# A bidirectional GRU scan over an image: the n gate's input product in the scan, the projection in 128x64 tiles

## The chip, the cores and the metric

The kernel runs on one Trainium2 chip, on 8 cores, each with its own image of a batch of 8; the cores don't exchange anything. The metric is device time of the slowest core in microseconds, lower is better. TensorE (PE) multiplies matrices, VectorE (DVE), ScalarE (ACT) and GpSimd (POOL) work elementwise, SyncE (SP) starts transfers. Each engine runs its own program in order and they meet at semaphores.

## The reference

The input is x, 8 x 192 x 128 x 128, float32. It is group-normalized (32 groups of 6 channels) and scanned in four directions (right, left, down, up) by the same small GRU with 64 channels; the mean of the four outputs is added to x.

```python
seq = xs.reshape(b * A, T, c) @ Wi.T + bi            # 192 -> 64 channels
x_gates = seq @ W_ih.T + b_ih                        # input parts of r, z, n
# for each of T = 128 steps, h starting at 0:
hg = h @ W_hh.T + b_hh
r = sigmoid(xr + hr)
z = sigmoid(xz + hz)
n = tanh(xn + r * hn)
h = (1.0 - z) * n + z * h
# then
out = hs @ Wo.T + bo                                 # 64 -> 192, four directions, mean, + x
```

## The kernel before, in words

Everything of one image stays on the core. The 128 partitions hold two directions at a time: 64 channels of the one that runs forward in one half, 64 of the one that runs backward in the other (LOW and HIGH, L55). Two chains, c = 0 and c = 1, hold the columns' and the rows' directions; each step handles 128 sequences, the free dimension N.

**Loading and statistics.** x is loaded in pieces (L225 to L232). VectorE takes bn_stats of each 512-pixel tile (L597), then small operations give one factor for each channel (L606 to L627). TensorE keeps itself occupied with filler products (keep_busy, L376). VectorE scales the projection's weights (L632 to L637), from which also the composed weights for the n gate's input product come (L363: Wi times W_in, 64 of the 128 output channels).

**Projection** (L412 to L431). There are 32 tiles of 512 pixels, taken as 16 pairs (one tile for each direction). Each tile of output has 128 channels: 64 of seq and 64 of xn, the n gate's input product. Its low product takes 128 input rows (low_part, L398), its high product 64 input rows (high_part, L404), each in two slabs of 256 pixels. Four PSUM banks rotate. ScalarE moves seq out (L304) and VectorE moves xn out (L650), 64 partitions by 512 each, both for every tile.

**Scan** (L526 on). 128 steps, two chains, so 256 half steps of one chain at one step, written A and B here where two neighbours are told apart. For each one:
- TensorE: x_r, x_z (input products of r and z, L453 and L468), b_n (bias of n's recurrent part, L461), v_r and u_r (the recurrent part of r, as W(v) - W(u), L490 and L495), h_n and h_z (recurrent parts of n and z, L504 and L511). Each is two 64x64 products: input products and b_n go from one half of the partitions to the other (off-diagonal tiles), recurrent ones stay in their half (diagonal tiles).
- ScalarE: gate_r (L318), write_br (the bias of r for the next step, L298), gate_z (L325, writes z in place over its pre-activation in PSUM), gate_n (L329).
- VectorE, in this order: t1 = r * hn (make_t1, L660, into PSUM), t2 = xn + t1 (make_t2, L666), v = z * h (make_v, L671), u = (z - 1) * n (make_u, L676). The new h is v - u.
- GpSimd: h = v - u (L271) and its addition to the sum over directions (L277).

x_z of a chain waits until u has read z (L470), because z lies in the bank that x_z writes. The order on TensorE in a half step is u_r, x_r of the other chain, h_n, b_n of the other, h_z, x_z of the other, v_r of the other (L529 to L538).

**Final stage.** The sum goes through the output weights (L559), VectorE adds bias and x (L691), and the results are stored.

Of the kernel before, what the change touches and what calls it, by code (L numbers as in the profile page):

```python
# [5 lines left out]
P = 128  # L6
D = 64
# [19 lines left out]
def gru_scan_2d_kernel(nc: bass.Bass, x, weights, prologue_weights, out):  # L27
# [29 lines left out]
    MARKED_AT = 6  # L57
    STATS = 20
# [6 lines left out]
    with ctx:  # L65
# [10 lines left out]
        xn = sb("xn", [P, HALF])  # L76
        hsum = sb("hsum", [P, HALF])
        wts = sb("wts", [P, w_size])
        scaled_low = sb("scaled_low", [P, P])
        scaled_high = sb("scaled_high", [P, 2, P])  # L80
# [7 lines left out]
        bxn = sb("bxn", [P, 1])  # L88
# [5 lines left out]
        r = sb("r", [P, 2, N])  # L94
        n_gate = sb("n_gate", [P, 2, N])
# [32 lines left out]
        z = [z_ps[c][:, 0:N] for c in range(2)]  # L128
# [3 lines left out]
        comp_ps = bank[1]  # L132
# [14 lines left out]
        zero_ready = sem("zero_ready")  # L147
        projected = sem("projected")
# [94 lines left out]
        def _(pool):  # L243
            pool.memset(minus_half[:, :], -0.5).then_inc(minus_half_ready, 1)
            pool.memset(scaled_high[:, :, :], 0.0).then_inc(zero_ready, 1)
# [18 lines left out]
            pool.wait_ge(stat_pe, 5)  # L264
# [24 lines left out]
        def _(act):  # L289
# [12 lines left out]
            for m in range(TILES):  # L302
                act.wait_ge(projected, m + 1)
                act.activation(tile_of(seq, m // 2)[HALVES[1 - m % 2]], proj_ps[m % 4][LOW, :], ACT.Identity,  # L304
                               bias=bseq[LOW, 0:1]).then_inc(seq_by_act, 1)
                if m == MARKED_AT + 4:
# [51 lines left out]
        def _(pe):  # L358
# [3 lines left out]
            for k, name in enumerate(("wi_low_rows", "wi_high_rows")):  # L362
                ins = pe.matmul(comp_ps[:, k * D:(k + 1) * D], prologue_weight(name)[LOW, :], weight("w_in")[LOW, :],  # L363
                                start=k == 0, stop=True, skip_group_check=True)
            ins.then_inc(stat_pe, 1)

# [31 lines left out]
            def low_part(m, k):  # L398
                pair, back = m // 2, m % 2
                to = slab_of(proj_ps[m % 4], k).rearrange("p (b i j) -> p b i j", i=2, j=2)  # L400
# [3 lines left out]
            def high_part(m, k):  # L404
                pair, back = m // 2, m % 2
                lanes = HALVES[back]
                to = slab_of(proj_ps[m % 4], k).rearrange("p (b i j) -> p b i j", i=2, j=2)
                return pe.matmul(to, scaled_high[lanes, back, :],  # L408
# [3 lines left out]
            for pair in range(PAIRS):  # L412
                m = 2 * pair
# [357 lines left out]
```

## Time and profile before

| | us |
|---|---|
| median of 3 runs | 488.27 (487.42 to 502.11) |
| profiled execution, device time | 485.54 |
| its span on the slowest core (core 5) | 483.7 |
| spans of the 8 cores | 474.7 to 483.7 |
| loading, to | about 59 |
| statistics, to | about 69 |
| projection, to | about 122 |
| scan, to | about 436 |
| final stage, to | the end |

A timeline row reads: start in us from the span's start, length in us, engine and line, operation, output <- inputs, tile or shape, how many instructions are merged in it, and in brackets how long the engine had been idle before and who released it. A matmul in float32 is two instructions. Matmuls are pipelined: their recorded length is longer than the distance at which they follow each other.

### The profile page before, as it was taken

The numbers are of one execution on the slowest core, as the hardware profiler recorded it, in microseconds if no ns is written. First come the engines' busy times: TensorE is split into PE (matmuls) and PEld (weight loads), VectorE is DVE, ScalarE is ACT, GpSimd is POOL, SyncE is SP. The second block draws the span as 40 slices with busy tenths as digits, with TensorE's granted clock in tenths as the row PEclk, the third lists the DMA queues.
The fourth block names the chain that finished last, engine by engine and source line by source line (L and its number), as shares of the span: only waits on it lengthen the run. The fifth ranks groups of instructions, "written<-read, shape, count | busy, mean of one in ns | idle before, by whom it ended". The sixth has DMA issues, their size and how long they took to land.

```text
span 483.7 us, 18648 instructions; the slowest of 8 cores (474.7 to 483.7 us)
## 1 busy us (share of the span) xinstructions
PE 409.1 (85%) x7744; PEld 287.5 (59%) x7744; DVE 355.8 (74%) x1180; ACT 277.9 (57%) x1059; POOL 233.7 (48%) x524
## 2 busy tenths in 40 slices
PE   0000599999899999999999989999999999998992
PEld 0000586666766666666666666666666666665551
DVE  0556825444788888888888878888888888885993
ACT  1000004444788888888888778888888888870000
POOL 0000005000477777777777767777777777761000
PEclk9999979999899999999999999999999999998997
DMA  7999500000000000000000000000000000003998
GB/s 192 227 228 280 210 1 0 1 0 1 2 4 3 5 3 3 4 3 5 4 3 3 3 3 4 3 5 3 3 4 3 5 4 3 3 3 118 329 331 266
DMA packets 9764, 27.50 MB, mean 57 GB/s; under 512 B 1360, under 2 KB 1360, under 8 KB 8400
## 3 DMA queue, kind: packets, MB, share of 16 engines
q1 hardware_dynamic: 5808, 18.88, 14.1%
q10 hardware_dynamic: 3872, 7.45, 4.8%
q8 instruction: 60, 0.98, 0.8%
q14 instruction: 24, 0.20, 0.1%
HBM read 13.73 MB, written 12.58 MB: 54 GB/s over the span
## 4 chain that ended last, share of the span: by engine, by line
DVE 44%; PE 21%; ACT 15%; DMA 9%; issue 6%; SPq 2%; DVEq 0%; POOL 0%
DVE bank L660 16%; DVE bank L666 16%; ACT n_gate L329 15%; DVE u L676 10%; DMA x_low<-x 9%; PE bank L559 7%; PE bank L401 7%; PE bank L408 4%; PE bank L379 2%; SPq L232 1%; SPq L228 1%; DVE hsum L597 1%; PE bank L458 0%; DVE xn L650 0%; DVE x_low L691 0%
## 5 line engine op out<-in xcount | busy, mean ns | idle before, releaser
L271 POOL TENSOR_TENSOR h<-v,u 128x128 f32<-128x128 f32 x256 | 116.9, 457 | 132.6 <-DVE u L676 132.6
L486 PE MATMUL bank<-h,wts 64*64 64x128 f32 x2024 | 165.8, 282 | 0.0
L475 PE MATMUL bank<-seq,wts 64*64 64x128 f32 x1024 | 115.2, 299 | 7.0 <-DVE u L676 1.4
L486 PEld LDWEIGHTS bank<-h,wts 64*64 64x64 f32 x2024 | 104.8, 132 | 27.2
L277 POOL TENSOR_TENSOR hsum<-hsum,h 128x128 f32<-128x128 f32 x256 | 118.2, 462 | 0.1
L465 PE MATMUL bank<-bias_ones,bias_row 64*64 64x128 f32 x1024 | 112.2, 295 | 0.0
L486 PE MATMUL bank<-v,wts 64*64 64x128 f32 x1012 | 110.7, 296 | 0.0
L458 PE MATMUL bank<-seq,wts 64*64 64x128 f32 x1024 | 101.8, 274 | 1.8 <-DVE xn L650 1.8
L676 DVE SCALAR_TENSOR_TENSOR u<-bank,n_gate 128x128 f32<-128x128 f32 x256 | 74.5, 291 | 38.5 <-ACT n_gate L329 35.2
L329 ACT ACTIVATE n_gate<-bank 128x128 f32<-128x128 f32 x256 | 71.1, 278 | 48.9 <-DVE bank L666 48.9
L480 PE MATMUL bank<-u,wr_minus 64*64 64x128 f32 x1012 | 97.7, 270 | 0.0
L475 PEld LDWEIGHTS bank<-seq,wts 64*64 64x64 f32 x1024 | 50.9, 132 | 67.5 <-DVE u L676 67.4
L325 ACT ACTIVATE bank<-bank,bz 128x128 f32<-128x128 f32 x256 | 84.4, 330 | 0.7 <-PE bank L486 0.7
L666 DVE TENSOR_TENSOR bank<-xn,bank 128x128 f32<-128x128 f32 x256 | 75.8, 296 | 8.9
L660 DVE TENSOR_TENSOR bank<-bank,r 128x128 f32<-128x128 f32 x256 | 76.7, 300 | 3.9 <-ACT r L318 2.8
L304 ACT ACTIVATE seq<-bank,bseq 64x512 f32<-64x512 f32 x32 | 21.8, 682 | 96.7 <-DVE bxn L644 70.5
L298 ACT ACTIVATE bank<-br 128x128 f32<-128x128 f32 x256 | 71.8, 281 | 8.0
L671 DVE TENSOR_TENSOR v<-bank,h 128x128 f32<-128x128 f32 x255 | 72.2, 283 | 0.2 <-ACT bank L325 0.2
L318 ACT ACTIVATE r<-bank 128x128 f32<-128x128 f32 x256 | 69.6, 272 | 2.1 <-PE bank L458 1.0
L458 PEld LDWEIGHTS bank<-seq,wts 64*64 64x64 f32 x1024 | 65.3, 132 | 2.3 <-ACT seq L304 2.2
L480 PEld LDWEIGHTS bank<-u,wr_minus 64*64 64x64 f32 x1012 | 63.4, 134 | 0.0
L465 PEld LDWEIGHTS bank<-bias_ones,bias_row 64*64 64x64 f32 x1024 | 51.2, 132 | 0.0
(68 smaller groups left out, 337.9 us busy)
## 6 DMA issues: line engine op xcount, KB each, us to landing
x_low<-x SPq DMA_DIRECT2D x6, 1024.0 KB, 34.4
x_high<-x SPq DMA_DIRECT2D x8, 512.0 KB, 24.9
out<-x_low SPq DMA_DIRECT2D x16, 256.0 KB, 4.2
out<-x_low ACTq DMA_DIRECT2D x16, 256.0 KB, 3.9
out<-x_high SPq DMA_DIRECT2D x16, 128.0 KB, 3.7
out<-x_high ACTq DMA_DIRECT2D x16, 128.0 KB, 4.0
x_low<-x SPq DMA_DIRECT2D x3, 512.0 KB, 13.7
hsum<-prologue_weights ACTq DMA_DIRECT2D x1, 576.0 KB, 8.6
```

The lines of the kernel that those rows point to most:

```text
L271: pool.tensor_tensor(h[:, c, t % 2, :], v[:, c, :], u[:, c, :], ALU.subtract).then_inc(h_made_or_added, 1)
L277: pool.tensor_tensor(px, px, lanes_of(h[:, c, t % 2, :], c), ALU.add).then_inc(h_made_or_added, 1)
L325: act.activation(z[c], z_ps[c][:, 0:N], ACT.Sigmoid, bias=bz[:, 0:1]).then_inc(z_ready[c], 1)
L329: act.activation(n_gate[:, c, :], t_ps[c][:, 0:N], ACT.Tanh).then_inc(n_ready[c], 1)
L458: pe.matmul(lanes_of(r_ps[c][:, 0:N], c)[there], wx[here, 0, here], line_of(seq, c, t)[here], start=False, stop=False, skip_group_check=Tr ...
L465: pe.matmul(hn_ps[c][there, 0:N], bias_row[here, :], bias_ones[here, :], start=True, stop=False, skip_group_check=True).then_inc(n_has_bia ...
L475: pe.matmul(lanes_of(z_ps[c][:, 0:N], c)[there], wx[here, 1, here], line_of(seq, c, t)[here], start=True, stop=False, skip_group_check=Tru ...
L480: last = pe.matmul(ps[lanes, 0:N], weights[lanes], what[lanes], start=False, stop=True, skip_group_check=True)
L486: last = pe.matmul(ps[lanes, 0:N], wh[lanes, gate, lanes], what[lanes], start=False, stop=True, skip_group_check=True)
L660: dve.tensor_tensor(t_ps[c][:, 0:N], hn_ps[c][:, 0:N], r[:, c, :], ALU.mult).then_inc(t1_ready[c], 1)
L666: dve.tensor_tensor(t1, line_of(xn, c, t), t1, ALU.add).then_inc(t2_ready[c], 1)
L676: dve.scalar_tensor_tensor(out=u[:, c, :], in0=z[c], scalar=1.0, in1=n_gate[:, c, :], op0=ALU.subtract, op1=ALU.mult).then_inc(u_ready[c], 1)
```

## The change

The n gate's input product is no longer composed into the projection. The projection computes only seq, 64 output channels, so that the two directions of a pair write the two halves of one PSUM bank; two pairs are taken together, all low products ahead of all high ones. seq of a pair leaves with one 128x512 instruction, on ScalarE for even pairs and on VectorE for odd ones. In the scan, x_n (two 64x64 products of W_in and seq) is made for each half step in the second part of hn's bank. t1 goes to SBUF, and t2 adds x_n, the n gate's input bias (a [128, 1] scalar) and t1 in one instruction. z is no longer in place but in the other chain's t bank, so x_z waits for z_ready in place of u_ready. The order on TensorE in a half step becomes u_r, x_r, x_z, h_n, x_n, b_n, h_z, v_r.

```diff
-        z = [z_ps[c][:, 0:N] for c in range(2)]
+        z = [t_ps[1 - c][:, N:2 * N] for c in range(2)]
...
-            for m in range(TILES):
-                act.wait_ge(projected, m + 1)
-                act.activation(tile_of(seq, m // 2)[HALVES[1 - m % 2]], proj_ps[m % 4][LOW, :], ACT.Identity,
-                               bias=bseq[LOW, 0:1]).then_inc(seq_by_act, 1)
+            for pair in range(0, PAIRS, 2):
+                for back in range(2):
+                    act.wait_ge(projected_half[back], pair + 1)
+                act.activation(tile_of(seq, pair), proj_ps[pair % 4][:, :], ACT.Identity,
+                               bias=bseq[:, 0:1]).then_inc(seq_by_act, 1)
...
+            def low_part(pair, back, k):
+                to = slab_of(proj_ps[pair % 4], k).rearrange("p (b i j) -> p b i j", i=2, j=2)[HALVES[1 - back]]
                 pe.matmul(to, scaled_low[:, :], natural(x_low, TILES - 1 - pair if back else pair, k, back),
                           start=k == 0, stop=False, skip_group_check=True)
...
+            for first in range(0, PAIRS, 2):
+                if first >= 4:
+
+                    pe.wait_ge(seq_by_act, first // 2 - 1)
+                    pe.wait_ge(seq_by_dve, first // 2 - 1)
...
+                for pair in (first, first + 1):
+                    for k in range(2):
+                        for back in range(2):
+                            low_part(pair, back, k)
...
+                for pair in (first, first + 1):
+                    for k in range(2):
+                        for back in range(2):
+                            last = high_part(pair, back, k)
+                            if k == 1:
+                                last.then_inc(projected_half[back], 1)
...
-
-                    pe.wait_ge(stat_dve, 19)
-                    pe.matmul(comp_ps[HIGH, P:P + 1], weight("w_in")[LOW, :], bseq[LOW, 0:1], start=True, stop=True,
-                              skip_group_check=True).then_inc(stat_pe, 1)
...
+            def x_n(t, c):
+                if t > 0:
+                    pe.wait_ge(t2_ready[c], t)
+                for here, there in (HALVES, HALVES[::-1]):
+                    pe.matmul(lanes_of(hn_ps[c][:, N:2 * N], c)[there], weight("w_in")[here, :],
+                              line_of(seq, c, t)[here], start=True, stop=True, skip_group_check=True)
+
+            def b_n(t, c):
+                for k, (here, there) in enumerate((HALVES, HALVES[::-1])):
+                    if k == 1:
+
+                        pe.wait_ge(r_has_x[c], 2 * (t + 1))
+                    pe.matmul(hn_ps[c][there, 0:N], bias_row[here, :], bias_ones[here, :], start=False, stop=False,
+                              skip_group_check=True).then_inc(n_has_bias[c], 1)
+
+            def x_z(t, c):
+                if t > 0:
+                    pe.wait_ge(z_ready[c], t)
                 for k, (here, there) in enumerate((HALVES, HALVES[::-1])):
                     if k == 1 and t > 0:
 
                         pe.wait_ge(n_has_bias[1 - c], 2 * (t + c))
...
                     u_r(t, c)
                     if then < T:
                         x_r(then, other)
+                        x_z(then, other)
                     h_n(t, c)
                     if then < T:
+                        x_n(then, other)
                         b_n(then, other)
                     h_z(t, c)
                     if then < T:
-                        x_z(then, other)
                         v_r(then, other)
...
-            for m in range(TILES):
-                dve.wait_ge(projected, m + 1)
-                dve.tensor_scalar(tile_of(xn, m // 2)[HALVES[m % 2]], proj_ps[m % 4][HIGH, :], bxn[HIGH, 0:1], None,
+            for pair in range(1, PAIRS, 2):
+                for back in range(2):
+                    dve.wait_ge(projected_half[back], pair + 1)
+                dve.tensor_scalar(tile_of(seq, pair), proj_ps[pair % 4][:, :], bseq[:, 0:1], None,
                                   ALU.add).then_inc(seq_by_dve, 1)
 
             def make_t1(t, c):
 
+                dve.wait_ge(r_ready[c], t + 1)
                 if t == 0:
                     dve.wait_ge(n_has_bias[c], 2)
                 else:
                     dve.wait_ge(pre_n[c], t)
-                dve.wait_ge(r_ready[c], t + 1)
-                dve.tensor_tensor(t_ps[c][:, 0:N], hn_ps[c][:, 0:N], r[:, c, :], ALU.mult).then_inc(t1_ready[c], 1)
+                dve.tensor_tensor(t1_sb[:, c, :], hn_ps[c][:, 0:N], r[:, c, :], ALU.mult).then_inc(t1_ready[c], 1)
 
             def make_t2(t, c):
 
                 dve.wait_ge(t1_ready[c], t + 1)
-                t1 = lanes_of(t_ps[c][:, 0:N], c)
-                dve.tensor_tensor(t1, line_of(xn, c, t), t1, ALU.add).then_inc(t2_ready[c], 1)
+                dve.scalar_tensor_tensor(out=t_ps[c][:, 0:N], in0=hn_ps[c][:, N:2 * N], scalar=b_ih[:, 2:3],
+                                         in1=t1_sb[:, c, :], op0=ALU.add, op1=ALU.add).then_inc(t2_ready[c], 1)
```

## Rows read from the trace of the kernel before

**Rows 1.** Chain of work that ended last, shares of the span by line
```profile
DVE bank L660 16%; DVE bank L666 16%; ACT n_gate L329 15%; DVE u L676 10%; DMA x_low<-x 9%; PE bank L559 7%; PE bank L401 7%; PE bank L408 4%; PE bank L379 2%; SPq L232 1%; SPq L228 1%; DVE hsum L597 1%; PE bank L458 0%; DVE xn L650 0%; DVE
```

**Rows 2.** Busy us (xinstructions) of PE, PEld, DVE, ACT, POOL; PEclk, DMA, GB/s
```profile
69.00:122.30 53.30, 51.22 (x270) 34.88 (x269) 24.50 (x34) 22.18 (x34) 6.92 (x1) 1.00 0.00 1
128.00:278.00 150.00, 146.60 (x3460) 103.41 (x3458) 126.67 (x495) 122.35 (x495) 108.37 (x248) 1.00 0.01 3
```

**Rows 3.** Chain in order of time, one half step of the scan
```profile
249.84 0.19 DVE u L676
...
250.08 0.31 DVE bank L660
...
250.41 0.31 DVE bank L666
...
250.75 0.29 ACT n_gate L329
...
251.06 0.19 DVE u L676
```

**Rows 4.** Timeline of the projection: before it, one pair, its end
```profile
65.07 4.10 PE L379 MATMUL bank<-wts 128*128 128x128 f32 x18
...
76.28 2.08 PE L401 MATMUL bank<-x_low,scaled_low 128*128 128x256 f32 x8
...
78.29 1.18 PE L408 MATMUL bank<-x_high,scaled_high 64*128 64x256 f32 x8
...
79.39 2.08 PE L401 MATMUL bank<-x_low,scaled_low 128*128 128x256 f32 x8
...
120.46 1.54 DVE L650 TENSOR_SCALAR xn<-bank,bxn 64x512 f32<-64x512 f32 x2 [1.57 <-PE bank L408]
```

**Rows 5.** Timeline of the scan, one half step from 251.06
```profile
251.40 0.33 PE L475 MATMUL bank<-seq,wts 64*64 64x128 f32 x2
...
251.42 0.33 PE L486 MATMUL bank<-v,wts 64*64 64x128 f32 x2
251.43 0.45 POOL L271 TENSOR_TENSOR h<-v,u 128x128 f32<-128x128 f32 x1 [0.33 <-DVE u L676]
251.44 0.33 ACT L325 ACTIVATE bank<-bank,bz 128x128 f32<-128x128 f32 x1
...
251.57 0.28 PE L475 MATMUL bank<-seq,wts 64*64 64x128 f32 x2
...
251.80 0.27 PE L480 MATMUL bank<-u,wr_minus 64*64 64x128 f32 x1
...
251.83 0.28 DVE L671 TENSOR_TENSOR v<-bank,h 128x128 f32<-128x128 f32 x1
...
251.94 0.33 PE L486 MATMUL bank<-h,wts 64*64 64x128 f32 x2
...
252.20 0.39 PE L486 MATMUL bank<-h,wts 64*64 64x128 f32 x4
```

**Rows 6.** Groups by line: count | busy us, mean ns of one | idle before
```profile
L660 DVE TENSOR_TENSOR bank<-bank,r 128x128 f32<-128x128 f32 x256 | 76.7, 300 | 3.9 <-ACT r L318 2.8 <-issue 0.6 <-PE bank L486 0.5
L666 DVE TENSOR_TENSOR bank<-xn,bank 128x128 f32<-128x128 f32 x256 | 75.8, 296 | 8.9
L676 DVE SCALAR_TENSOR_TENSOR u<-bank,n_gate 128x128 f32<-128x128 f32 x256 | 74.5, 291 | 38.5 <-ACT n_gate L329 35.2
...
L671 DVE TENSOR_TENSOR v<-bank,h 128x128 f32<-128x128 f32 x255 | 72.2, 283 | 0.2 <-ACT bank L325 0.2
...
L691 DVE SCALAR_TENSOR_TENSOR x_low<-bank,wts,x_low 128x512 f32<-128x512 f32 x32 | 22.5, 746 | 5.9 <-PE bank L559 4.6
...
L597 DVE BATCH_NORM_STATS2 hsum<-x_low 128x6 f32<-128x512 f32 x32 | 19.6, 680 | 6.7 <-DMA x_low<-x 6.7
...
L635 DVE TENSOR_SCALAR scaled_high<-hsum,sm 64x64 f32<-64x64 f32 x2 | 0.5, 244 | 0.0
...
L585 DVE TENSOR_SCALAR wr_minus<-wts 64x64 f32<-64x64 f32 x2 | 0.4, 206 | 0.0
```

More of the change, by code:

```diff
@@ L94, in gru_scan_2d_kernel @@
         r = sb("r", [P, 2, N])
+        t1_sb = sb("t1_sb", [P, 2, N])
         n_gate = sb("n_gate", [P, 2, N])
@@ L146, in gru_scan_2d_kernel @@
         stat_root = sem("stat_root")
-        zero_ready = sem("zero_ready")
-        projected = sem("projected")
+        projected_half = [sem(f"projected_half{back}") for back in range(2)]
         seq_by_act = sem("seq_by_act")
@@ L359, in _ @@
             pe.wait_ge(w_loaded, 32)
[L362 to L365, printed above, removed]
             def over_groups(to, what):
@@ L406, in high_part @@
                 lanes = HALVES[back]
[L407 to L408 removed]
+                return pe.matmul(to, scaled_high[lanes, :],
                                  natural(x_high, PAIRS - 1 - pair if back else pair, k, back)[lanes], start=False,
                                  stop=True, skip_group_check=True)
[L412 to L434 removed]
@@ L453, in x_r @@
                 pe.wait_ge(br_written[c], t + 1)
+                for here, there in (HALVES, HALVES[::-1]):
+                    pe.matmul(lanes_of(r_ps[c][:, 0:N], c)[there], wx[here, 0, here], line_of(seq, c, t)[here],
+                              start=False, stop=False, skip_group_check=True).then_inc(r_has_x[c], 1)
+            def x_n(t, c):
+                if t > 0:
+                    pe.wait_ge(t2_ready[c], t)
+                for here, there in (HALVES, HALVES[::-1]):
+                    pe.matmul(lanes_of(hn_ps[c][:, N:2 * N], c)[there], weight("w_in")[here, :],
[9 more added lines that the diff above has]
+                    pe.wait_ge(z_ready[c], t)
                 for k, (here, there) in enumerate((HALVES, HALVES[::-1])):
@@ L457, in x_r @@
                         pe.wait_ge(n_has_bias[1 - c], 2 * (t + c))
-                    pe.matmul(lanes_of(r_ps[c][:, 0:N], c)[there], wx[here, 0, here], line_of(seq, c, t)[here],
-                              start=False, stop=False, skip_group_check=True).then_inc(r_has_x[c], 1)
-            def b_n(t, c):
-                if t > 0:
-                    pe.wait_ge(t1_ready[c], t)
-                for here, there in (HALVES, HALVES[::-1]):
-                    pe.matmul(hn_ps[c][there, 0:N], bias_row[here, :], bias_ones[here, :], start=True, stop=False,
-                              skip_group_check=True).then_inc(n_has_bias[c], 1)
-            def x_z(t, c):
-                if t > 0:
-                    pe.wait_ge(u_ready[c], t)
-                for k, (here, there) in enumerate((HALVES, HALVES[::-1])):
-                    if k == 1:
-                        pe.wait_ge(r_has_x[c], 2 * (t + 1))
                     pe.matmul(lanes_of(z_ps[c][:, 0:N], c)[there], wx[here, 1, here], line_of(seq, c, t)[here],
@@ L513, in h_z @@
                 of_gate(z_ps[c], 1, h_before(t, c)).then_inc(pre_z[c], 1)
-            pe.wait_ge(seq_by_act, TILES)
+            pe.wait_ge(seq_by_act, PAIRS // 2)
             pe.wait_ge(bias_step, 4)
-            pe.wait_ge(seq_by_dve, TILES)
+            pe.wait_ge(seq_by_dve, PAIRS // 2)
             for c in range(2):
                 x_r(0, c)
+                x_n(0, c)
                 b_n(0, c)
@@ L522, in _ @@
             x_r(1, 0)
+            x_n(1, 0)
             b_n(1, 0)
```

64 lines of the change are left out of this document (19 added, 45 removed).

## Prediction

> **What bounds the kernel now.** I read the spans of the cores first (the two dies at the same clock), then the chain that ended last, which by line names t1 (L660), t2 (L666), the n gate (L329) and u (L676), then x loading, then the final products and the projection's two products (L401, L408) [rows 1]. The busy times by stage come next [rows 2]: in the projection TensorE is busy 51.2 of 53.3 us, and VectorE and ScalarE under half of it; in the scan all are busy much of the time, so busy shares don't say what binds there. The chain of one half step does [rows 3]: u starts at 249.84, t1 at 250.08, t2 at 250.41, the n gate at 250.75, the next u at 251.06. That is 0.24 + 0.33 + 0.34 + 0.31 = 1.22 us (1.21 over many), 256 times. Three of the four are VectorE's, in its program order, and TensorE isn't in the chain. The reader should see that a half step costs what t1, t2, n and u cost one behind another; TensorE's products count only if they come so late that t1, z or r slips.
>
> **The projection.** Before, a pair of tiles takes 4 low products (128 rows, 128 output channels) one behind another and 4 high products (64 rows) two at a time. The low part takes 78.29 - 76.28 = 2.01 us, the high part 79.39 - 78.29 = 1.10 [rows 4]. Twice the products in line cost 0.91 more, so four in line (or eight two at a time; each product is two instructions) cost 0.90 and each part pays about 0.20 once. After, a low product has 64 output channels, and the forward and backward ones go to different halves of the output. If two such tiles run side by side, a group of two pairs has 8 low products two at a time (1.81 + 0.20 = 2.01) and 8 high ones two at a time (2.01): 4.02 against 2 x 3.11 = 6.22. Eight groups: 8 x 2.20 = 17.6 us less.
> Do they run side by side? The trace has no 128x64 tile. It has 64x64 tiles that share their 64 input rows and differ in output half: x_z at 251.40 and v_r at 251.42, which between them use all four quarters [rows 5], with different moving data. The two low products are the same situation with both row halves joined. Bounds: 17.6, or nothing (rival 2). I take 17.6.
> Evacuation: one 128x512 instruction for each pair in place of four 64x512 ones, alternately on ScalarE and VectorE. It had slack before and has more now. Only the last counts: VectorE ran two in 1.54 us from 120.46, ahead of the scan's first product [rows 4]; after, one follows the last product, so 0.8 us less. The smaller scaling work gains nothing, because the first low product waits behind TensorE's 18 filler instructions, which run until 69.17 [rows 4]. The one product of the n bias with its waits goes too; it is worth something between nothing and one high part (1.1 us), and I take nothing. Projection in all: -18.4 us.
>
> **The scan, VectorE.** t1 is written to SBUF instead of PSUM. v is the same operation with the same kinds of inputs and an SBUF output: 283 ns against 300 [rows 6]. So -17 ns.
> t2 becomes a scalar_tensor_tensor with a per-partition scalar, inputs from PSUM and SBUF, output in PSUM. Built up from v: 283, +8 for the three-operand form (u 291), +17 for the PSUM output (t1 against v), plus what reading the [128,1] scalar costs. No row has that alone. From above: the final pass (L691) is u's form with such a scalar over 512 columns, 746 ns. VectorE's slope is the 384 more columns at, as an estimate from bn_stats (680 ns at 512) against v (283 at 128), (680 - 283)/384 = 1.03 ns, so u at 512 would be 291 + 384 x 1.034 = 688, which leaves 58. From below: tensor_scalar over 64x64 takes 244 ns with the scalar and 206 with an immediate, 38 [rows 6]. I take 50, nearer to L691, which is the form in question. So t2 = 358 ns against 296, +62. It waits for t1, so nothing hides it. If the scalar were read ahead during that wait, t2 would be +12.
> Sum for a half step: -17 + 62 = +45 ns (+33 to +53 by the bounds of the scalar, -5 if it is hidden). 256 x 45 = +11.5 us (8.4 to 13.6, or -1.3). t1's two waits only change places; both are past when VectorE comes to them.
>
> **The scan, TensorE.** I walk one half step with u(A) starting at 0 (251.06) and a period of 1.255. Before, x_z and v_r start at 0.34 with u's arrival and u_r and x_r follow, last at 0.74; h_n waits for POOL's h (0.37 to 0.83) and starts at 0.88; h_z's last four start at 1.14 [rows 5]. After:
> - u_r and x_r(B) at 0.34, last start about 0.51. r is ready to run 0.2 us earlier, but ScalarE reaches it only behind n(B). This gains nothing.
> - x_z(B) now waits for z(B), 0.38 + 0.33 + 0.04 = 0.75 [rows 5]. Behind it in TensorE's order stand h_n(A), x_n, b_n and h_z(A); h_n(A) needs POOL's h at 0.88 anyway, so 0.13 is spare. If that cover went, each 0.1 beyond it would move t1 once 0.1 more is used up.
> - x_n(B), new, four instructions, waits for t2(B), 0.55 + 0.36 + 0.04 = 0.95. h_z(A) is queued behind it, but follows h_n on its own tiles at about 1.1, so it is hidden. b_n follows x_n in the same tiles and ends near 1.6, in the next half step's idle part.
> - v_r(B) moves ahead of u: it needs v (0.77 + 0.28 + 0.04, a little later with the longer t2) and runs behind h_z at about 1.35 to 1.5, before u_r at 1.255 + 0.34 = 1.59.
> The off-diagonal tiles then hold 4 products in place of 3, 4 x 0.22 = 0.9 us (two rounds each, at half of a 256-column instruction's 0.225 us) of 1.255: room. z's new place lets x_z go before u is read; that is off the chain. The net of TensorE is 0; bounds are a gain of nothing (it isn't in the chain) and rival 3.
>
> **Sum.** -18.4 + 11.5 = -6.9 us. The profiled execution was 485.5 us (span 483.7), so 478.6 in its terms; the median shown, 488.3, is 2.7 above it, so about 481.4. The prologue, loads and final stage are untouched.
>
> **Rivals.**
> 1. The scalar costs nothing behind t1's wait: -18.4 - 1.3 = -19.7, 468.6. For: the wait leaves time to fetch it. Against: the scalar forms' durations are longer though their starts had waits too.
> 2. Column tiles do not run side by side: low products stay at 0.225 us for each instruction, the projection gains only the last evacuation (0.8), and the scan pays its 11.5: 499.0, slower. Against: rows 5.
> 3. The other side by one mechanism: h_z(A) is held behind b_n(B), because TensorE starts products in program order over all tiles. Then x_z, x_n and b_n (six rounds of 0.11, the last starting 0.55 after x_z) stand ahead of h_z's second round (0.11) and its end (0.28), then z (0.05 later, 0.33 + 0.05 long), which releases the next x_z: 0.55 + 0.11 + 0.28 + 0.05 + 0.38 = 1.37 for a half step. 256 x (1.37 - 1.21) = +41, less 18.4: 511. It decides once the loop exceeds 1.21 + 18.4/256 = 1.28. Against it: v_r's first products start at 251.42, before x_z's second ones at 251.57, which precede them in the program [rows 5]. The Trainium skill, "TensorE: Matmul & The Clock Gate", Part 3, section "The mechanism", says that matmuls start and end in strict program order; by that rule this rival would hold and 511 follow, and the two rows of this trace speak against it.
> 4. VectorE's new t2, with two operands in SBUF (t1 and the scalar), is held by POOL's h. That runs 251.43 to 251.89 and t2 falls inside it, at 0.55. Held to 0.83, t2 starts 0.28 late in each half step: 72 us more, 553. v and t2 before, each with one SBUF input, ran beside POOL at constant durations, so the rows neither bear it out nor exclude it. The Trainium skill, "SBUF — State Buffer", section "Who interferes with whom", says that a VectorE instruction with two SBUF inputs contends with a GpSimd one that reads SBUF; whether a scalar counts as an input no row here shows.
>
> **How the numbers follow.** Forecast 0.63, rival 1 0.12, rival 2 0.07, rival 3 0.12 (mild forms, z or h_n late by some 10 ns, among it), rival 4 0.06. The likeliest case's own range is 477 to 486: the scalar's bounds give 478.3 to 483.5, the bias product up to 1.1 us less, and I allow 2 us more for small TensorE delays. 8 in 10 needs rivals 1 and 2 beside it: 467 to 500. A measurement of this kernel can tell about 2% from no change, 478.5 and 498.0. The forecast falls under 478.5 in a quarter of its cases (0.16), which with rival 1 makes faster 0.28; the rest of it is within (0.47, and 0.03 of rival 2 and of mild rival 3); slower 0.22.
>
> **What would show it.** Right: the projection stage near 34 us with low parts of 2.0 for two pairs; t1 near 283 ns and t2 near 358; chain still t1, t2, n, u with 1.25 a half step; no idle on VectorE before v or t1. Wrong: t2 near 308 (rival 1); low parts of 3.8 for two pairs (rival 2); TensorE in the chain, VectorE waiting for z or h_n, half steps of 1.37 (rival 3); t2 starting with POOL's end or lasting 0.6 (rival 4).

## The result, and the profile after

The changed kernel takes 518.15 us (516.01 to 521.53), against 487.85 us (486.6 to 502.11) for the kernel before: ratio 1.066, interval 1.061 to 1.071. It is slower by 30 us, and lies outside the predicted range (467 to 500). The 502.11 belongs to a slower state that an execution of any of these kernels can fall into; ratios here go by the other executions. Its profiled execution took 516.0 us, with a span of 514.1 on core 6.

First the page of the kernel after: span, busy times, and the chain that ended last, by engine and by line.

```profile
span 514.1 us, 20636 instructions; the slowest of 8 cores (503.9 to 514.1 us)
PE 389.9 (76%) x8762; PEld 293.8 (57%) x8762; DVE 385.4 (75%) x1151; ACT 280.9 (55%) x1035; POOL 233.0 (45%) x523
...
PE 64%; ACT 17%; issue 3%; DVE 1%; DVEq 0%; POOL 0%
PE bank L466 21%; PE bank L477 20%; ACT bank L321 17%; PE bank L448 8%; PE bank L553 7%; PE bank L391 3%; PE bank L397 3%; PE bank L441 0%; DVE x_low L679 0%; PE bank L370 0%; PE bank L456 0%; DVE seq L638 0%; DVEq L64 0%; PE bank L434 0%; ACT h_turned L330 0%
```

Before, t1, t2, n and u on VectorE and ScalarE made up the chain [rows 1]. Now VectorE has 1% of it. In its place stand x_z (L466), the recurrent products (L477), z's Sigmoid (L321) and x_n (L448). TensorE leads the chain, yet it is busy for 76% of the span, where it was 85% before: it is not full, it waits.

The windows of the kernel after for the projection and for 150 us of the scan, with the columns of [rows 2]:

```profile
69.00:100.00 31.00, 31.00 (x254) 16.73 (x252) 5.41 (x8) 5.18 (x9) 6.92 (x1) 1.00 0.00 1
130.00:280.00 150.00, 127.50 (x3386) 100.81 (x3379) 128.79 (x423) 112.76 (x423) 92.80 (x212) 1.00 0.01 3
```

GpSimd has two instructions in a half step, so 212 of them are 106 half steps of 1.415 us. In 150 us of the kernel before it was 248, so 124 of 1.21 us [rows 2]. That is 256 x 0.205 = +52 us. TensorE's granted clock is 1.00 in both, so the clock has no part in it.

The timeline of the projection of the kernel after:

```profile
68.36 2.03 PE L391 MATMUL bank<-x_low,scaled_low 128*64 128x256 f32 x16
...
77.47 2.04 PE L391 MATMUL bank<-x_low,scaled_low 128*64 128x256 f32 x16
...
79.44 2.03 PE L397 MATMUL bank<-x_high,scaled_high 64*64 64x256 f32 x16
...
81.40 2.03 PE L391 MATMUL bank<-x_low,scaled_low 128*64 128x256 f32 x16
...
101.23 0.75 DVE L638 TENSOR_SCALAR seq<-bank,bseq 128x512 f32<-128x512 f32 x1 [3.17 <-PE bank L397]
...
102.24 0.44 PE L441 MATMUL bank<-seq,wts 64*64 64x128 f32 x4 [1.16 <-DVE seq L638]
```

Two pairs take 1.97 us for their low products and 1.96 for their high ones (77.47, 79.44, 81.40). From the first low product to the scan's first product it is 33.9 us, against 53.3 before: -19.4 us, where 18.4 was predicted. The window of 150 us gives the scan a little too much. From the first u to the last the scan takes 311.9 us before (124.19 to 436.11) and 363.0 after (104.34 to 467.30), so +51.0, and its first u comes 19.9 us sooner. Together that is +31 us, and the two spans differ by +30.4. The whole loss is in the scan.

The costliest groups of the kernel after, from its page (count | busy us, mean ns | idle before, releaser):

```profile
L466 PE MATMUL bank<-seq,wts 64*64 64x128 f32 x1024 | 114.1, 297 | 53.4 <-ACT bank L321 53.0
L321 ACT ACTIVATE bank<-bank,bz 128x128 f32<-128x128 f32 x256 | 87.6, 342 | 79.8 <-PE bank L477 79.6
...
L653 DVE SCALAR_TENSOR_TENSOR bank<-bank,wts,t_sb 128x128 f32<-128x128 f32 x256 | 91.9, 359 | 9.2
...
L648 DVE TENSOR_TENSOR t_sb<-bank,r 128x128 f32<-128x128 f32 x256 | 74.7, 292 | 27.3 <-PE bank L477 2.3
```

t2 takes 359 ns (358 predicted) and t1 292 (283). What the forecast did not have are the two waits that point at each other: x_z waits for z, and z waits for a product of L477. One half step of the chain in order of time shows their loop:

```profile
249.73 0.35 ACT bank L321
250.08 0.04 issue
250.12 0.33 PE bank L466 x2
...
250.57 0.11 PE bank L448 x2
...
250.80 0.33 PE bank L477 x2
251.13 0.02 issue
251.15 0.35 ACT bank L321
```

From z to z it is 1.42 us. The timeline of the kernel after for the same half step, with TensorE's products in it:

```profile
250.12 0.33 PE L466 MATMUL bank<-seq,wts 64*64 64x128 f32 x2 [0.21 <-ACT bank L321]
...
250.41 0.28 PE L448 MATMUL bank<-seq,wts 64*64 64x128 f32 x2
...
250.58 0.28 PE L477 MATMUL bank<-h,wts 64*64 64x128 f32 x2
...
250.64 0.27 PE L456 MATMUL bank<-bias_ones,bias_row 64*64 64x128 f32 x2
...
250.75 0.27 PE L456 MATMUL bank<-bias_ones,bias_row 64*64 64x128 f32 x2
...
251.15 0.34 ACT L321 ACTIVATE bank<-bank,bz 128x128 f32<-128x128 f32 x1 [0.32 <-PE bank L477]
```

z(A) needs h_z(A), whose last products start at 250.58. It starts 0.57 us after them, and 0.40 us after the last of b_n (250.75), which stands ahead of h_z in TensorE's program and which z doesn't need. The profile names L477 as releaser; that line is h_z's and v_r's alike, and v_r's last product starts at 250.80. Which product lets z go is what the first runs ask.

The trace also holds the moments at which semaphores were raised (medians over the scan). In the kernel after, h_z's semaphore goes up 0.54 us behind the start of h_z's last product, and always 0.06 us behind the last one of b_n. In the kernel before it goes up 0.29 us behind the same start. So h_z's end is signalled a quarter of a microsecond late, directly behind that of a product which it doesn't need.

### The profile page after: what moved, and what is told of

The parts are those of the page before. It is cut to its first block, busy times and chain, and to the rows that moved or that the text cites. A ratio compares the mean times of both kernels' runs of the same rounds, so it can differ in the third digit from the quotient of the medians.

```text
span 514.1 us, 20636 instructions; the slowest of 8 cores (503.9 to 514.1 us)
## 1 busy us (share of the span) xinstructions
PE 389.9 (76%) x8762; PEld 293.8 (57%) x8762; DVE 385.4 (75%) x1151; ACT 280.9 (55%) x1035; POOL 233.0 (45%) x523
## 4 chain that ended last, share of the span: by engine, by line
PE 64%; ACT 17%; issue 3%; DVE 1%; DVEq 0%; POOL 0%
PE bank L466 21%; PE bank L477 20%; ACT bank L321 17%; PE bank L448 8%; PE bank L553 7%; PE bank L391 3%; PE bank L397 3%; PE bank L441 0%; DVE x_low L679 0%; PE bank L370 0%; PE bank L456 0%; DVE seq L638 0%; DVEq L64 0%; PE bank L434 0%; ACT h_turned L330 0%
## 5 line engine op out<-in xcount | busy, mean ns | idle before, releaser
L477 PE MATMUL bank<-h,wts 64*64 64x128 f32 x2024 | 181.5, 295 | 0.0
L466 PE MATMUL bank<-seq,wts 64*64 64x128 f32 x1024 | 114.1, 297 | 53.4 <-ACT bank L321 53.0
L321 ACT ACTIVATE bank<-bank,bz 128x128 f32<-128x128 f32 x256 | 87.6, 342 | 79.8 <-PE bank L477 79.6
L466 PEld LDWEIGHTS bank<-seq,wts 64*64 64x64 f32 x1024 | 50.6, 131 | 115.8 <-ACT bank L321 115.8
L441 PE MATMUL bank<-seq,wts 64*64 64x128 f32 x1024 | 113.8, 297 | 1.2 <-DVE seq L638 1.2
L448 PE MATMUL bank<-seq,wts 64*64 64x128 f32 x1024 | 101.1, 272 | 0.0
L653 DVE SCALAR_TENSOR_TENSOR bank<-bank,wts,t_sb 128x128 f32<-128x128 f32 x256 | 91.9, 359 | 9.2
L477 PEld LDWEIGHTS bank<-h,wts 64*64 64x64 f32 x2024 | 98.4, 131 | 0.2 <-POOL h L266 0.2
L456 PE MATMUL bank<-bias_ones,bias_row 64*64 64x128 f32 x1024 | 98.6, 268 | 0.0
L477 PE MATMUL bank<-v,wts 64*64 64x128 f32 x1012 | 97.4, 269 | 0.0
L648 DVE TENSOR_TENSOR t_sb<-bank,r 128x128 f32<-128x128 f32 x256 | 74.7, 292 | 27.3 <-PE bank L477 2.3
L659 DVE TENSOR_TENSOR v<-bank,h 128x128 f32<-128x128 f32 x255 | 74.4, 292 | 16.2
L293 ACT ACTIVATE bank<-br 128x128 f32<-128x128 f32 x256 | 72.1, 282 | 8.0
L456 PEld LDWEIGHTS bank<-bias_ones,bias_row 64*64 64x64 f32 x1024 | 65.3, 131 | 0.0
L448 PEld LDWEIGHTS bank<-seq,wts 64*64 64x64 f32 x1024 | 64.6, 131 | 0.2
```

Of the source, the lines that this page charges most:

```text
L321: act.activation(z[c], z_ps[c][:, 0:N], ACT.Sigmoid, bias=bz[:, 0:1]).then_inc(z_ready[c], 1)
L441: pe.matmul(lanes_of(r_ps[c][:, 0:N], c)[there], wx[here, 0, here], line_of(seq, c, t)[here], start=False, stop=False, skip_group_check=Tr ...
L448: pe.matmul(lanes_of(hn_ps[c][:, N:2 * N], c)[there], weight("w_in")[here, :], line_of(seq, c, t)[here], start=True, stop=True, skip_group ...
L456: pe.matmul(hn_ps[c][there, 0:N], bias_row[here, :], bias_ones[here, :], start=False, stop=False, skip_group_check=True).then_inc(n_has_bi ...
L466: pe.matmul(lanes_of(z_ps[c][:, 0:N], c)[there], wx[here, 1, here], line_of(seq, c, t)[here], start=True, stop=False, skip_group_check=Tru ...
L477: last = pe.matmul(ps[lanes, 0:N], wh[lanes, gate, lanes], what[lanes], start=False, stop=True, skip_group_check=True)
```

## The experiments

**1. Taking x_n and b_n out of z's way.** Four variants of the kernel after. In the first, z is in its own bank as before and x_z comes late, with the waits as before (cut short here); in the second only h_z's call moves.

```diff
 # e1_old_order: z in place, order u_r, x_r, h_n, x_n, b_n, h_z, x_z, v_r
-        z = [t_ps[1 - c][:, N:2 * N] for c in range(2)]
+        z = [z_ps[c][:, 0:N] for c in range(2)]
...
 # e2_hz_first
                     h_n(t, c)
+                    h_z(t, c)
                     if then < T:
                         x_n(then, other)
                         b_n(then, other)
-                    h_z(t, c)
```

> The changed kernel with only the order of the scan and the place of z put back: z lies in its own bank, x_z stands behind h_z and waits for u, the order is u_r, x_r, h_n, x_n, b_n, h_z, x_z, v_r. Theory A (the loop z, x_z, the products behind it, h_z, z sets the half step): the loop is cut, VectorE's chain binds again at about 1.255 us a half step, time 478 to 485. Theory B (the added product x_n and the longer t2 cost it whatever the order): half step stays near 1.42, time above 510. In between (485 to 505) a second loop takes over, to be read from the chain.

> The changed kernel with h_z moved ahead of x_n and b_n on TensorE; z's new place and x_z's early position stay. If z is released late because h_z's completion waits for the products ahead of it in the program (x_n, b_n), z starts about 0.2 us earlier after h_z and the half step falls from 1.42 to 1.25 to 1.30 (time 478 to 492). If the wait for z ahead of h_n is what costs, whatever stands between, nothing changes: 1.40 or more, above 512.

Measured: 471.68 us (470.85 to 472.52), ratio 0.971, interval 0.963 to 0.978; and 473.22 us (470.34 to 476.1), 0.974, 0.958 to 0.989. Both kernels keep the change but not the loop, and both are faster than the kernel before, the second by 1 to 4%. Both came out below the times that were expected of them (478 to 485, 478 to 492), since VectorE's chain was reckoned too long (below). The timeline of the second, around z:

```profile
250.68 0.28 PE L477 MATMUL bank<-h,wts 64*64 64x128 f32 x2
...
250.79 0.27 PE L477 MATMUL bank<-h,wts 64*64 64x128 f32 x1
...
250.93 0.28 ACT L293 ACTIVATE bank<-br 128x128 f32<-128x128 f32 x1
...
251.01 0.28 PE L477 MATMUL bank<-v,wts 64*64 64x128 f32 x2
...
251.15 0.32 ACT L321 ACTIVATE bank<-bank,bz 128x128 f32<-128x128 f32 x1
```

Here z starts 0.36 us behind h_z's own last product and only 0.14 behind v_r's, so v_r doesn't hold it. Nor does TensorE: h_z's semaphore goes up 0.29 us behind its last start, and ScalarE comes to z only 0.22 us behind the start of write_br (L293), without having stood idle. In the first, where b_n is ahead of h_z but the late x_z takes z's wait out of the loop, the timeline has

```profile
250.87 0.28 PE L477 MATMUL bank<-h,wts 64*64 64x128 f32 x2
...
250.95 0.28 PE L456 MATMUL bank<-bias_ones,bias_row 64*64 64x128 f32 x2
...
251.02 0.28 ACT L293 ACTIVATE bank<-br 128x128 f32<-128x128 f32 x1
...
251.21 0.33 PE L477 MATMUL bank<-v,wts 64*64 64x128 f32 x2
...
251.36 0.34 ACT L321 ACTIVATE bank<-bank,bz 128x128 f32<-128x128 f32 x1
```

z starts at 251.36, 0.41 behind b_n's last product, 0.49 behind h_z's and 0.34 behind write_br, so here it does wait, by 0.12 us. h_z's semaphore goes up 0.45 us behind its last start, 0.06 behind b_n's. Then x_n is doubled, and b_n alone is taken out of the way:

```diff
 # e5_two_xn
                         x_n(then, other)
+                        x_n(then, other)
...
 # e11_only_bn_behind
                         x_n(then, other)
-                        b_n(then, other)
                     h_z(t, c)
                     if then < T:
+                        b_n(then, other)
                         v_r(then, other)
```

> The changed kernel with x_n made twice (the second overwrites the first with the same values), both ahead of b_n and h_z. If TensorE reports a product as done only after those ahead of it in the program, z waits for two more rounds of 0.11 in each half step though h_z itself starts no later: half step 1.42 + 0.22 = 1.64, time 570 to 576, and z starts about 0.40 after b_n's last start. If only h_z's own end counts, the four tiles have room and nothing changes: 518.

> The kernel after with one line moved: b_n is called behind h_z, not ahead of it; x_n stays ahead. In the kernel after z starts 0.40 us after the last start of b_n and 0.57 after the last start of h_z, in the run with x_n twice 0.41 after b_n again, and where h_z stood ahead of both 0.36 after its own last product. Theory: z is let go when all that stands ahead of h_z in the program has ended, b_n last. With b_n behind, h_z and x_n end about together, z starts 0.2 earlier, the loop over z falls from 1.42 to about 1.2, below VectorE's, and the time is that of the run with both behind, 470 to 476 us. Rival: it is x_n ahead of h_z, which waits for h_n's bank or for line_of's columns, that holds z; then moving b_n alone gives little, 505 to 518 us.

Measured: 576.46 us (575.15 to 577.78), 1.187, and 473.24 us (471.76 to 474.83), 0.975, 0.970 to 0.980. The timeline of the kernel with x_n twice:

```profile
250.42 0.33 PE L466 MATMUL bank<-seq,wts 64*64 64x128 f32 x2 [0.25 <-ACT bank L321]
...
251.09 0.28 PE L477 MATMUL bank<-h,wts 64*64 64x128 f32 x2
...
251.25 0.28 PE L456 MATMUL bank<-bias_ones,bias_row 64*64 64x128 f32 x2
...
251.66 0.34 ACT L321 ACTIVATE bank<-bank,bz 128x128 f32<-128x128 f32 x1 [0.61 <-PE bank L477]
```

One more x_n (two pairs of instructions, 0.11 us apart) makes the loop 0.22 us longer, 1.64, and again z starts 0.41 behind b_n's last product and h_z's semaphore goes up 0.06 behind b_n's. The time is just above that of the first theory (570 to 576). h_z itself started 0.22 later here too, which the theory had not said: it started with the second x_n, although its data and its own tiles were free. With b_n alone behind h_z, its semaphore goes up 0.29 us behind its last start again, z starts 0.35 after that start, and the time is that of both behind, as expected (470 to 476). So the order of two calls that share neither tile nor data with h_z is worth 45 us, and the last product ahead of h_z in the program is what holds z, not x_n as such.

**2. The kernel before with the new order.** Two forms, which differ in where t1 is written. In both, t1's two waits stay in their old order (first for h_n, then for r).

```diff
 # both: before, z in the other chain's bank, order u_r, x_r, x_z, h_n, b_n, h_z, v_r
 # e3_before_new_order
-                dve.tensor_tensor(t_ps[c][:, 0:N], hn_ps[c][:, 0:N], r[:, c, :], ALU.mult)
+                dve.tensor_tensor(t1_sb[:, c, :], hn_ps[c][:, 0:N], r[:, c, :], ALU.mult)
 # e8_new_order_t1_psum
+                dve.tensor_tensor(hn_ps[c][:, N:2 * N], hn_ps[c][:, 0:N], r[:, c, :], ALU.mult)
```

> The kernel before with only z's new place, t1 in SBUF and the new order (u_r, x_r, x_z, h_n, b_n, h_z, v_r); xn still comes from the projection, so there is no x_n and t2 has no scalar. Theory A (the loop through z): two rounds of 0.11 fewer stand in the loop than in the changed kernel, half step 1.18 to 1.30, so 480 to 510; with 1.20 exactly it shows that x_n is what makes the loop binding. Theory B (the new order is harmless): 1.195, 484.

> The kernel before with z's new place and the new order, and t1 in the unused half of hn's PSUM bank, so that t2 has one SBUF input again; no x_n, no scalar. If in the earlier run t2's two SBUF inputs caused all of the loss, t2 is back at 296 ns and the half step at 1.21 or a little less: 480 to 486. If the new order alone costs something, the half step is 1.24 or more and the chain goes through TensorE: above 492.

Measured: 516.96 us, 1.064 (1.057 to 1.071); and 487.21 us, 1.002 (0.999 to 1.005). The new order without x_n costs nothing: with b_n alone ahead, h_z's semaphore goes up 0.29 us behind its last start, as before. The second came out 1 us above the 480 to 486 of its first theory. The first was above both of its theories, and lost its 31 us elsewhere, as its groups over 150 us of the scan show:

```profile
L667 DVE TENSOR_TENSOR bank<-xn,t_sb 128x128 f32<-128x128 f32 x113 | 47.3, 418 | 3.9
...
L278 POOL TENSOR_TENSOR hsum<-hsum,h 128x128 f32<-128x128 f32 x113 | 58.1, 514 | 0.0
```

t2 with xn and t1 both in SBUF takes 418 ns in place of 296 [rows 6], between 299 where GpSimd is idle and 592, and GpSimd's addition goes from 462 to 514. This is the contention of rival 4, but between two tensors in SBUF; the scalar of the kernel after is no such input, since its t2 takes 358 to 360 ns in all 256 half steps, whether GpSimd runs or not.

**3. What t2's scalar costs.** The immediate in the first two kernels leaves the n gate's input bias out of the computation, so their output is not complete.

```diff
 # e4_old_order_immediate (on the first order above), e7_hz_first_immediate (on the second)
-                dve.scalar_tensor_tensor(out=t_ps[c][:, 0:N], in0=hn_ps[c][:, N:2 * N], scalar=b_ih[:, 2:3],
+                dve.scalar_tensor_tensor(out=t_ps[c][:, 0:N], in0=hn_ps[c][:, N:2 * N], scalar=0.0,
...
 # e10_bias_in_tanh (on the second), e12_after_bias_in_tanh (on the kernel after)
-                act.activation(n_gate[:, c, :], t_ps[c][:, 0:N], ACT.Tanh)
+                act.activation(n_gate[:, c, :], t_ps[c][:, 0:N], ACT.Tanh, bias=b_ih[:, 2:3])
 # and t2 a tensor_tensor of x_n and t1
```

> As e1, with an immediate 0 in place of the [128,1] scalar in t2, so the n gate's input bias is left out of the computation. My sum says the scalar costs 50 ns in each half step: t2 about 308 ns, half step 50 ns under that of e1, time 13 us under e1. If the scalar is hidden or free: same as e1.

> e2 (h_z ahead of x_n and b_n) with an immediate 0 for the scalar in t2; the n gate's input bias is left out. VectorE's chain would be 0.059 shorter: half step 1.18, 256 x 0.059 = 15 us under e2, 458. If TensorE's products bind first, as they did with the old order (466), it stays at 463 or more.

> The kernel after with h_z directly behind h_n, and the n gate's input bias given to ScalarE's Tanh as its bias instead of to VectorE's t2 as a scalar; t2 is then a plain addition of a PSUM and an SBUF operand. All of the output is computed. t2 should fall from 359 to about 300 ns, as where the scalar was an immediate 0. Two theories on ScalarE: its operations cost the same with a bias column (n stays at 278 ns), then the time is that of the run with the immediate, 464.5 us. Or the column costs what it seems to in z's Sigmoid (342 ns with a bias, PSUM to PSUM, against 272 for r's Sigmoid without one), then n goes to 340 ns, the chain t1, t2, n, u is as long as with the scalar in t2, and the time stays near 473 us. I hold the first to be likelier, 464 to 467.

> The kernel after, in its own order (x_n and b_n ahead of h_z), with the n gate's input bias moved from t2 to ScalarE's Tanh; all of the output is computed. t2 should go from 359 to 300 ns. If the loop z, x_z, x_n, b_n, h_z, z on TensorE sets the half step, t2 is not on it and the time stays at 516 to 519 us. If t2 with its scalar were what made the kernel slower, the time would fall by 7 to 15 us, to 503 to 511 us.

Measured: 466.54 us, 464.49 us, 478.94 us (477.63 to 482.05) and 519.46 us (516.37 to 522.56). t2 falls from 359 to 300 ns with the immediate, so the scalar is 59 ns. It brings 5 and 9 us, not the 13 and 15 that VectorE's sum gave (the second is as its alternative had it, 463 or more); another loop is nearly as long, which is taken up at the end of the next part. The last run came out as the first of its theories: on the kernel after a shorter t2 brings nothing, t2 is not in its loop. For the third, with the bias in Tanh, both theories were too cheap (464 to 467, and 473). Its group of the n gate over 150 us:

```profile
L325 ACT ACTIVATE n_gate<-bank,wts 128x128 f32<-128x128 f32 x118 | 43.3, 367 | 18.3 <-DVE bank L652 11.4
```

Tanh goes from 278 to 367 ns with a bias column, +89 ns on the chain, more than the 59 saved.

**4. Whether VectorE had slack before.** The repaired kernels run at 1.23 us in a half step where VectorE's predicted loop was 1.255.

```diff
 # e6_swapped_waits: before, t1 waits for r first, then for h_n
 # e9_before_scalar_t1 (e15_before_immediate_t1: scalar=0.0)
-                dve.tensor_tensor(t_ps[c][:, 0:N], hn_ps[c][:, 0:N], r[:, c, :], ALU.mult)
+                dve.scalar_tensor_tensor(out=t_ps[c][:, 0:N], in0=hn_ps[c][:, 0:N], scalar=zero[:, 0:1],
+                                         in1=r[:, c, :], op0=ALU.add, op1=ALU.mult)
```

> The kernel before with one edit: t1 waits for r first and for h_n second, as in the changed kernel. In the earlier runs of this study u to t1 was 0.21 in place of 0.24. If the order of the waits does that, 256 x 0.03 = 5 to 8 us less than before (478 to 481). If it was t1's SBUF output or another thing, no difference (485).

> The kernel before, whole, with t1 as a scalar_tensor_tensor that adds a column of zeros ahead of its product: t1 should go from 300 to about 359 ns, nothing else is changed. It asks what 59 ns on VectorE's path cost in the kernel before. Theory of the prediction, that VectorE's own program order (t1, t2, v, u, then the other chain's t1) is the loop, and every ns counts in every half step: 254 x 0.059 = 15 us, 502.8 us. Theory now, that the loop is that of one chain over two half steps (h_n, t1, t2, n, u, GpSimd's h, h_n), so that a ns counts in every second half step: 7.5 us, 495.3 us.

> The kernel before with t1 as a scalar_tensor_tensor that adds an immediate 0 ahead of its product; output in PSUM as before. If the scalar column alone is dear, t1 stays at 300 to 308 ns and the time within 2 us of the kernel before (t1's start 0.235 us behind u's). If the form with three operands is what costs, t1 takes 359 ns again and the time goes to 505 us.

Measured: 485.79 us, ratio 0.998 (0.994 to 1.001); 505.0 us (502.21 to 508.0), 1.040 (1.033 to 1.046); 485.79 us, 1.001 (0.997 to 1.005). The three-operand form is free, and swapping the waits alone doesn't change the time. The zero column costs 19 us. That is 4 more than the theory of VectorE's own order said (15), and the theory that a ns on VectorE counts in every second half step only (7.5) fell. The chain of that run:

```profile
250.07 0.37 DVE bank L662
...
251.11 0.19 DVE u L679
...
251.36 0.37 DVE bank L662
```

It is 1.29 us from t1 to t1: +0.06 for t1 itself, and t1 starts 0.25 us behind u's start where it was 0.24 [rows 3].

What the swapped waits do shows in the chain of that kernel, with t1 written to PSUM:

```profile
250.28 0.15 DVE u L676
...
250.49 0.30 DVE bank L660
...
251.45 0.22 DVE u L676
...
251.72 0.31 DVE bank L660
```

In 116 of 255 half steps t1 follows u by 0.21 us, nearer than in any half step of the kernel before (0.24 [rows 3]), in others by up to 0.27. The semaphores say why (medians). Before, r is the wait that stands second, and t1 starts 93 ns behind r's semaphore in every half step. With the waits swapped, h_n stands second, and t1 mostly starts 94 ns behind h_n's. So the swap frees t1 from r, and the loop over h_n takes over at once: the half step is 1.206 us against 1.211. The form of section 2 that writes t1 to SBUF and keeps the old order of the waits has u and t1 at

```profile
250.68 0.19 DVE u L677
...
250.92 0.30 DVE t_sb L661
```

These are 0.24 us apart, and again 93 ns behind r's semaphore, so writing to SBUF doesn't bring t1 nearer.

**5. The bias as a product, and t1 once more.** b_n and the input bias become one product of 256 columns for each half, ahead of x_n, with the rows of ones split so that row 0 of a half serves columns 0 to 127 and row 32 the rest.

```diff
 # e13_bias_in_product, on e2_hz_first: b_n ahead of x_n, t2 a tensor_tensor
-                    pe.matmul(hn_ps[c][there, 0:N], bias_row[here, :], bias_ones[here, :], start=False, stop=False,
+                    pe.matmul(hn_ps[c][there, 0:2 * N], bias_row[here, :], bias_ones[here, :], start=True, stop=False,
...
 # e14_scalar_t1_in_sbuf, on e13_bias_in_product
-                dve.tensor_tensor(t1_sb[:, c, :], hn_ps[c][:, 0:N], r[:, c, :], ALU.mult)
+                dve.scalar_tensor_tensor(out=t1_sb[:, c, :], in0=hn_ps[c][:, 0:N], scalar=zero[:, 0:1],
+                                         in1=r[:, c, :], op0=ALU.add, op1=ALU.mult)
```

> The kernel after with h_z directly behind h_n, and the n gate's input bias written by TensorE: b_n becomes one product of 256 columns for each half, with two rows of weights (the hidden bias for columns 0 to 127, the input bias for 128 to 255), ahead of x_n, which adds to it; t2 is a plain addition. All of the output is computed. It asks where the 59 ns of the scalar are cheapest. Theory: VectorE and the loop over h_n set the half step, TensorE has the room for 128 more columns in two of its four tiles (x_r, x_z, x_n and b_n start a pair every 0.11 us, ten pairs are 1.07 us of a half step of 1.20), so t2 falls to 300 ns and the time is that with the immediate, 464 to 467 us. Rival: the longer b_n holds back v_r or the next u_r, TensorE is then the bound at 1.25 us or more in a half step, and the time is 475 us or above, above the run with the scalar in t2 (473).

> The kernel whose n bias comes from a 256-column product (466.05 us), with t1 as a scalar_tensor_tensor that adds a column of zeros first; t1 is still written to SBUF. t1 should take about 355 ns in place of 292. In the kernel before the same edit cost 19 us, 0.075 us in a half step: 0.06 of duration and the rest from t1's start, 0.25 us behind u's start in place of 0.235 (0.20 to 0.21 where t1 is a tensor_tensor to SBUF and VectorE is the bound). If the late start belongs to the scalar column, VectorE's loop is 0.37 + 0.02 + 0.31 + 0.02 + 0.29 + 0.02 + 0.25 = 1.28 here too, and the time 484 us. If it belongs to t1's output in PSUM, the loop is 1.23, tied with the loop over h_n (1.20 and half of 0.06), and the time 472 to 475 us.

Measured: 466.05 us (464.97 to 466.84), ratio 0.959 (0.955 to 0.963); and 473.95 us (472.17 to 477.28), 0.978 (0.970 to 0.986). The first is the fastest complete kernel of the study, 20 us under the kernel before and 52 under the kernel after. Its theory was right (464 to 467): TensorE had room for the 128 columns more. In the second t1 takes 346 ns and the chain reads

```profile
250.63 0.14 DVE u L672
...
250.84 0.35 DVE t_sb L655
...
252.08 0.36 DVE t_sb L655
```

t1 starts 0.21 behind u. With the same scalar, the output in PSUM and the old order of the waits it was 0.25. The time fits the theory of the output in PSUM (472 to 475), but this run also waits for r first, and the two kernels compared in section 4 speak for the waits: PSUM with r first reaches 0.21, SBUF with h_n first stays at 0.24. In both kernels with the zero column t1 starts 109 ns behind the semaphore of the wait that stands second, 16 ns more than without it.

## Why the prediction was wrong, point by point

- **Projection, -18.4: right.** Measured -19.4, low products of two pairs 1.97 us (2.0 predicted), the stage 33.9 us (34). Products to different column tiles do run side by side, and rival 2 fell.
- **t1 and t2 alone: right.** 359 ns for t2 (358). The scalar was priced at 50, at most 58, from the final pass, and is 59. t1 is 9 ns longer than said in the kernel after. Rival 1 (a free scalar) and rival 4 (t2 held by GpSimd's h) fell.
- **VectorE's sum, +45 ns in a half step: the right sign, mis-sized.** The run with h_z first has 1.232 us against 1.212, +20 ns, and the two medians with the projection's 19.4 taken out (473.2 + 19.4 - 485.7 = 6.9 us) give 27. I looked for slack, and the run of the zero column says that there was none: 59 ns there cost 75. The term that the sum lacked is t1's start. It said that t1's two waits "only change places; both are past when VectorE comes to them". Before, r's semaphore goes up only 93 ns ahead of t1, and t1 starts at that distance in every half step; with r waited for first t1 starts 30 ns sooner behind u. From start to start the run with h_z first has -13 ns from t1 to t2, +63 from t2 to n, and -30 from u to t1: +20.
- **TensorE in the scan, 0: this step failed.** It said of h_z(A) that it "is queued behind it, but follows h_n on its own tiles at about 1.1, so it is hidden". It asked only for the place of the tiles, and as to the start of h_z it was so: in the kernel after h_z's products start 0.01 and 0.06 us from x_n's, and 0.12 behind h_n's last. But h_z's end is signalled behind b_n's, z is let go 0.40 us behind the start of the last b_n, and the loop z, x_z, x_n, b_n, z closes in 1.42 us, above VectorE's 1.23. The forecast of 1.255 us and an unchanged chain missed by this wait.
- **Rival 3 had the loop, by another link, and its price nearly right.** It had 1.37 us in a half step and 511 us; measured are 1.42 and 518. It let h_z start only behind b_n. That didn't happen; it is h_z's end that comes behind b_n's. From b_n's last start to z's this costs 0.40 us where the rival had 0.44, and from x_z's first start to b_n's last it is 0.63 in place of 0.55. That the two links cost nearly the same is luck. I gave it 0.12 because v_r's products start ahead of x_z's second ones [rows 5]. The rows were read rightly and meant the wrong thing: they are starts, while z waits for an end. The starts in the kernel after are out of order too (h_z at 250.58, ahead of b_n at 250.75), and z comes behind b_n all the same. The Trainium skill, "TensorE: Matmul & The Clock Gate", Part 3, section "The mechanism", has matmuls start and end in program order. Of the ends the runs bear this out (h_z's semaphore 0.06 us behind b_n's in the kernel after, the first order and the one with x_n twice, and 0.29 behind its own last start where b_n is no obstacle), of the starts they don't.
- **Rival 4's rule** was real in a kernel that I built, not in the one predicted. The Trainium skill, "SBUF — State Buffer", section "Who interferes with whom", says that a VectorE instruction with two SBUF inputs contends with a GpSimd one that reads SBUF. The run in which t2 read xn and t1 from SBUF agrees: 299 ns alone, 418 in the mean beside GpSimd. A [128,1] scalar beside t1 in SBUF is not held up in these runs (358 to 360 ns throughout).
- **The range** ended at 500 because the likeliest case was held against rivals 1 and 2 only. A rival with a whole loop of its own, whose only counter-evidence was of another kind than the question, deserved the range up to its price.

In the kernel after t1 starts 0.48 us behind h_n's last product (250.30 to 250.78), where it is 0.39 in the fastest kernels. This is the same effect once more: x_z's last product, ahead of h_n in the program, starts with h_n's (250.29), and h_n's semaphore goes up 0.06 us behind x_z's, 0.37 behind its own last start instead of 0.29. It isn't in the loop.

What stays open. With x_n twice h_z starts 0.34 us behind h_n's last product, with the second x_n, though nothing that it needs is missing; with one x_n it follows h_n by 0.12. Why was not taken apart. That the fastest kernels, whose t2 is 59 ns shorter for a gain of only 5 to 9 us, are bound by h_n rather than by VectorE is argued: t1 starts 93 ns behind h_n's semaphore in them, and no run changed GpSimd's part. And why t1 needs 93 ns behind the wait that stands second, while 62 to 66 behind the first are enough, is not known.

## What to carry to other kernels

When products are put into an engine's program, ask for each of them which result stands behind it in the order, who waits for that result, and whether this waiter releases something ahead of it: such a loop costs its whole length, even where tiles and data are separate. Put the product that somebody waits for first and those with slack behind it; here one moved call was worth 45 us. When the argument is about a wait, look at ends (a waiter's start minus a product's last start, where the waiter had nothing else to do), never at starts of products alone.

## What the runs showed of the hardware that was not expected

- The end of a product was signalled no earlier than those of the products ahead of it in the program, though they were in other tiles and started later: h_z's semaphore goes up 0.06 us behind b_n's, and z starts 0.40 us behind the last b_n, in three kernels (half steps of 1.23, 1.42 and 1.64 us). Behind its own last start that is 0.45 to 0.54 us, against 0.29 where b_n is behind it or done.
- A [128,1] scalar read by VectorE costs 59 ns on 128 columns (359 to 300), a bias column on ScalarE's Tanh 89 ns (278 to 367). As 128 more columns of a product on TensorE, which had room, the same bias was the cheapest: 466 us against 473 and 479.
- Of t1's two waits the one that stands second in the program costs more: t1 starts 93 ns behind its semaphore (109 with the scalar column), and 62 to 66 ns behind that of the first where h_n doesn't hold it. With r second t1 starts 0.24 us behind u, with r first down to 0.21, whether it writes SBUF or PSUM.
